# A recommender tower rewritten in units of 256 samples, with ten tables picked by one-hot matmuls and the pairs regrouped on chip

### What does this kernel compute?

```python
def reference(dense_ctx, ids, tbl_0, ..., tbl_26, W_top1, b_top1, W_top2, b_top2, W_top3):
    # e: 2048 samples x 27 features x 128, one row of each table per sample
    e = jnp.stack([tbl_0[ids[:, 0]], ..., tbl_26[ids[:, 26]]], axis=1)
    dot = jnp.einsum('bnd,bmd->bnm', e, e)
    idx = np.array([i * 27 + j for j in range(1, 27) for i in range(j)])
    z = dot.reshape(2048, 27 * 27)[:, idx]            # 351 pairs
    h = jnp.concatenate([z, dense_ctx], axis=1)       # 2048 x 367, dense_ctx has 16 columns
    h = jnp.maximum(h @ W_top1 + b_top1, 0.0)         # 367 -> 512
    h = jnp.maximum(h @ W_top2 + b_top2, 0.0)         # 512 -> 256
    return h @ W_top3                                 # 256 -> 1
```

### What was edited?

The kernel is rewritten. It works in eight units of 256 samples (two tiles) instead of four slabs of 512; the last unit's layers run in two trips of one tile. Tables 1 and 2 (1250 rows, ten chunks each) are picked too, so 17 features are gathered, and the picking matmuls are 256 samples wide. One-hots are made for half a feature at a time (four or five chunks) by one broadcast comparison, from ids that a DMA broadcasts to all partitions; the ring of one-hots holds three of these bunches. The dot products no longer go through DRAM: VectorE transposes them in blocks of 32 by 32, ScalarE packs the pairs of each anchor, and TensorE turns the 351 pairs of a tile in three transposes. `eT` is double-buffered, the dot products of a tile run during the next tile's step, and TensorE's steps are interleaved and unrolled, with no loop on any engine.

```diff
-TILE, TILES_PER_SLAB = 128, 4
-SLAB = TILE * TILES_PER_SLAB
-SLABS = SAMPLES // SLAB
+UNIT_TILES = 2
+UNIT = UNIT_TILES * TILE
+UNITS = SAMPLES // UNIT
...
-PICKED_ROWS = {5: 1000, 11: 1000, 15: 1000, 17: 1000, 18: 1000, 24: 1000, 25: 1000, 26: 1000}
+PICKED_ROWS = {5: 1000, 11: 1000, 15: 1000, 17: 1000, 18: 1000, 24: 1000, 25: 1000, 26: 1000, 1: 1250, 2: 1250}
...
-CHUNKS = [PICKED_ROWS[f] // CHUNK for f in PICKED]
+CHUNKS = [-(-PICKED_ROWS[f] // 128) for f in PICKED]
...
+BUNCHES = 2
+BUNCH = max(CHUNKS) // BUNCHES
+PER_TILE = NP * BUNCHES // UNIT_TILES
+EARLY = NP // 2 * BUNCHES
+BEFORE_DOTS = 4
+RING = 3
+ID_SLOTS = 4
+RAW = 4
...
+TRIPS = [(2 * u, 2 * u + 2) for u in range(UNITS - 1)] + [(TILES - 2, TILES - 1), (TILES - 1, TILES)]
...
+            for n in range(TILES):
+                if n < 2:
+                    pool.wait_ge(index_loaded[n], 16)
+                for a, f in enumerate(GATHERED):
+                    if n >= 2 and a % PER_BANK == 0:
+                        pool.wait_ge(turned_filled, NB * (n - 2) + a // PER_BANK + 1)
+                    pool.indirect_dma_start(
+                        rows[:, n % 2, a, :], None, tables[f],
+                        bass.IndirectOffsetOnAxis(ap=index[:, n, f:f + 1].bitcast(U32), axis=0),
+                    ).then_inc(gathered[n % 2][a // PER_BANK], 16)
...
+            def load_ids(i):
+                u, k = i // NP, i % NP
+                if i >= ID_SLOTS:
+                    sp.wait_ge(onehot_ready, BUNCHES * (i - ID_SLOTS + 1))
+                sp.dma_start(ids_of[:, i % ID_SLOTS, :],
+                             picked_ids[k:k + 1, u * UNIT:(u + 1) * UNIT].partition_broadcast(128)
+                             .rearrange("p o b -> p (o b)")).then_inc(ids_loaded[i % ID_SLOTS], 16)
...
-                to = grams if whole else last_grams[trip - WHOLE]
-                n = (t1 - t0) * TILE
-                each = n // GROUPS
-                for g in range(GROUPS):
-                    sp.dma_start(to[:, :, g * each:(g + 1) * each], z[g * 32:g * 32 + FEATURES, :, t0 * GROUP:t1 * GROUP])\
-                      .then_inc(grams_stored, 16)
...
-                sp.wait_ge(grams_stored, 16 * GRAM_STORES * (trip + 1))
-                for part in range(PARTS):
-                    i = part * ANCHORS
-                    src = bass.AP(to.tensor, (i * WRAPPED + i + 1) * n, [[(WRAPPED + 1) * n, ANCHORS], [n, SHIFTS], [1, n]])
-                    sp.dma_start(zT[0:PAIRS, part, cols], src).then_inc(zT_loaded, 16)
...
+            def pack(n):
+                act.wait_ge(dots_regrouped, n + 1)
+                if n >= 1:
+                    act.wait_ge(zturn_filled, n)
+                flat = pairs[:, :, :].rearrange("p j i -> p (j i)")
+                by_anchor = bass.AP(flat.tensor, flat.offset + GROUP,
+                                    [list(flat.ap[0]), [GROUP + 1, FEATURES], [GROUP, SHIFTS]])
+                nc.scalar.copy(packed[:, :, :], by_anchor).then_inc(pairs_packed, 1)
...
+            def copy_zT(n):
+                act.wait_ge(zturn_filled, n + 1)
+                if n >= ZT_TILES:
+                    act.wait_ge(layer_filled, MLP * (n // UNIT_TILES - 2) + H1C)
+                at = n % ZT_TILES * TILE
+                nc.scalar.copy(zT[0:PAIRS, :, at:at + TILE],
+                               zturn[0:PAIRS, 0:PARTS * TILE].rearrange("p (a b) -> p a b", a=PARTS))\
+                  .then_inc(zT_copied, 1)
...
+            def one_hots(i):
+                u, k, chunks = bunch(i)
+                n = len(chunks)
+                at = u * NP + k
+                if i % BUNCHES == 0:
+                    dve.wait_ge(ids_loaded[at % ID_SLOTS], 16 * (at // ID_SLOTS + 1))
+                if i >= RING:
+                    dve.wait_ge(onehot_used, i - RING + 1)
+                nc.vector.tensor_tensor(
+                    onehot[:, i % RING, 0:n, :],
+                    ids_of[:, at % ID_SLOTS, :].unsqueeze(1).to_broadcast([128, n, UNIT]),
+                    row_of[:, chunks.start:chunks.stop].unsqueeze(2).to_broadcast([128, n, UNIT]),
+                    ALU.is_equal).then_inc(onehot_ready, 1)
+
+            def split_low(k):
+                dve.wait_ge(hi_split, k + 1)
+                part = chunks_of(k)
+                nc.vector.tensor_tensor(lo[:, part], raw_of(k), hi[:, part].bitcast(F32),
+                                        ALU.subtract).then_inc(lo_split, 1)
+
+            def regroup(n):
+                dve.wait_ge(dots_filled, 2 * (n + 1))
+                if n >= 1:
+                    dve.wait_ge(pairs_packed, n)
+                by_pair = dots[:, :, 0:HALF * FEATURES].rearrange("p h (q j) -> p j h q", q=HALF)
+                nc.vector.transpose(pairs[:, 0:FEATURES, :].rearrange("p j (h q) -> p j h q", h=2), by_pair)
+                nc.vector.transpose(pairs[:, FEATURES:WRAPPED, :].rearrange("p j (h q) -> p j h q", h=2),
+                                    by_pair[:, 0:SHIFTS, :, :]).then_inc(dots_regrouped, 1)
...
+            at = NP * BUNCHES
+            for n in range(TILES):
+                upto = min(EARLY + PER_TILE * (n + 1) + BEFORE_DOTS + RING - 1, BUNCHES_IN_ALL)
+                while at < upto:
+                    one_hots(at)
+                    at += 1
+                regroup(n)
...
-            def spread_ids(s, k, first):
...
-                nc.tensor.matmul(idb[k % 2][0:CHUNK, :], spread[:, k * CHUNK:(k + 1) * CHUNK],
-                                 pids[:, bass.ds(s * SLAB, SLAB)], start=True, stop=True).then_inc(idb_filled, 1)
...
+            picks_done = [0]
+
+            def picks(count):
+                for i in range(picks_done[0], picks_done[0] + count):
+                    u, k, chunks = bunch(i)
+                    at = u * NP + k
+                    bank = pick[at % 2]
+                    if i % BUNCHES == 0 and at >= 2:
+                        pe.wait_ge(pick_copied, at - 1)
+                    if u == 0 and i % BUNCHES == 0:
+                        pe.wait_ge(lo_split, k + 1)
+                    pe.wait_ge(onehot_ready, i + 1)
+                    for c, chunk in enumerate(chunks):
+                        part = slice(chunk * DIM, (chunk + 1) * DIM)
+                        first = chunk == FIRST[k]
+                        last = chunk == FIRST[k] + CHUNKS[k] - 1
+                        nc.tensor.matmul(bank[:, 0:UNIT], hi[:, part], onehot[:, i % RING, c, :], start=first, stop=False)
+                        op = nc.tensor.matmul(bank[:, 0:UNIT], lo[:, part], onehot[:, i % RING, c, :], start=False, stop=last)
+                    op.then_inc(onehot_used, 1)
+                picks_done[0] += count
...
+            def turn_pairs(n):
+                pe.wait_ge(pairs_packed, n + 1)
+                if n >= 1:
+                    pe.wait_ge(zT_copied, n)
+                for part in range(PARTS):
+                    src = packed[:, part * ANCHORS:(part + 1) * ANCHORS, :].rearrange("p i k -> p (i k)")
+                    op = nc.tensor.transpose(zturn[0:PAIRS, part * TILE:(part + 1) * TILE], src, ident[:, :])
+                op.then_inc(zturn_filled, 1)
...
+            picks(EARLY)
+            pe.wait_ge(ident_loaded, 16)
+            for n in range(TILES - 1):
+                u = n // 2 - 1
+                turn_rows(n, 0)
+                picks(2)
+                if n % 2 == 1 and u >= 0:
+                    dense_layer(u, 1)
+                elif u >= 1:
+                    dense_layer(u - 1, 5)
+                turn_rows(n, 1)
+                if n >= 1:
+                    dot_products(n - 1, 0)
+                picks(2)
+                if n % 2 == 1 and u >= 0:
+                    dense_layer(u, 2)
+                elif u >= 1:
+                    dense_layer(u - 1, 6)
+                turn_rows(n, 2)
+                if n >= 1:
+                    dot_products(n - 1, 1)
+                picks(2)
+                if n % 2 == 1 and u >= 0:
+                    dense_layer(u, 3)
+                turn_rows(n, 3)
+                picks(2)
+                if n == 0:
+                    pe.wait_ge(weights_loaded, 16 * (PARTS + 4))
+                else:
+                    turn_pairs(n - 1)
+                if n % 2 == 1 and u >= 0:
+                    dense_layer(u, 4)
+                turn_rows(n, 4)
+                picks(2)
+                if n % 2 == 0 and u >= 0:
+                    dense_layer(u, 0)
...
```

More of the change, by code:

```diff
@@ L44 @@
 H1C, H2C = H1 // 128, H2 // 128
+MLP = H1C + H2C + 1
 PER_BANK = 4
@@ L48 @@
 NB = len(BANKFULS)
[L49 to L97, removed]
+TRIPS = [(2 * u, 2 * u + 2) for u in range(UNITS - 1)] + [(TILES - 2, TILES - 1), (TILES - 1, TILES)]
+WHOLE = UNITS - 1
+ZT_TILES = 4
 def first_layer_rows():
@@ L110, in first_layer_rows, with row_numbers, build @@
         dense += DENSE_IN[part]
[L111 to L130, removed]
+        rows += [-1] * (128 - PART_ROWS[part])
+    return np.array(rows)
+def row_numbers():
```

(251 more changed lines are left out.)

366 lines of the change are left out of this document (108 added, 258 removed).

### What does the profiler show before the change?

The page is one execution under the profiler, slowest core; times in us unless marked ns, Lnnn a source line. Parts: engine busy times, 40 slices in busy tenths (PEclk is TensorE's granted clock), DMA queues, the critical chain, the costliest instruction groups (busy, mean ns, idle before and its releaser), DMA issues.

```text
span 430.2 us, 12214 instructions
## 1 busy us (share of the span) xinstructions
PE 340.5 (79%) x5208; PEld 235.8 (55%) x5208; DVE 182.8 (43%) x290; ACT 153.0 (36%) x230; POOL 300.3 (70%) x308
## 2 busy tenths in 40 slices
PE   1968964979889954998998899989995178889546
PEld 0645743757657541665673566756644135457446
DVE  3864943546955940364450862744511101212100
ACT  2342435262432611644442435444432113234212
POOL 5887877777777777777777777777777777776000
PEclk9995998697969995999999899999998579999787
DMA  4442642222222564222223642222236522445030
GB/s 119 151 141 72 166 122 57 52 57 54 56 57 52 142 177 120 58 52 58 55 55 105 193 146 57 52 58 52 57 84 190 153 55 57 113 128 108 15 69 0
DMA packets 43449, 38.35 MB, mean 89 GB/s; under 512 B 21349, under 2 KB 36052, under 8 KB 43392
## 3 DMA queue, kind: packets, MB, share of 16 engines
q0 software_dynamic: 9728, 19.94, 18.2%
q1 hardware_dynamic: 33366, 17.46, 14.8%
q10 hardware_dynamic: 306, 0.20, 0.2%
HBM read 28.72 MB, written 8.86 MB: 87 GB/s over the span
## 4 chain that ended last, share of the span: by engine, by line
PE 47%; DMA 14%; ACT 10%; POOL 10%; issue 9%; SPq 7%; DVE 1%; POOLq 0%; ACTq 0%
PE pick L564 12%; PE pick L565 10%; PE dots L587 10%; POOL rows L254 10%; PE layer L614 8%; DMA grams<-z 6%; SPq L308 4%; ACT eT L377 4%; PE turned L539 3%; DMA zT<-grams 2%; ACT eT L370 2%; DMA rows<-in_tbl,index 2%; DMA b2s<-in_b 2%; PE idb L548 2%; ACT z L408 2%
## 5 line engine op out<-in xcount | busy, mean ns | idle before, releaser
L254 POOL DMA_INDIRECT rows<-in_tbl,index x304 | 300.1, 987 | 95.5 <-issue 91.7
L488 DVE TENSOR_SCALAR onehot<-idb,row_of 125x512 fp32r<-125x512 f32 x192 | 130.0, 744 | 122.7 <-PE pick L565 98.8
L564 PE MATMUL pick<-onehot,hi 125*128 125x512 f32 x224 | 98.8, 441 | 1.4 <-DVE onehot L488 1.0
L565 PE MATMUL pick<-onehot,lo 125*128 125x512 f32 x224 | 94.4, 421 | 0.0
L587 PE MATMUL dots<-eT 128*27 128x27 f32 x4096 | 59.3, 196 | 20.0 <-issue 13.3
L587 PEld LDWEIGHTS dots<-eT 128*27 128x27 f32 x4096 | 48.2, 106 | 36.1 <-issue 31.2
L539 PE MATMUL turned<-ident,rows 128*128 128x128 f32 x304 | 45.4, 286 | 23.4 <-ACT eT L370 15.1
L564 PEld LDWEIGHTS pick<-onehot,hi 125*128 125x128 f32 x224 | 46.6, 208 | 20.3 <-issue 5.9
L614 PE MATMUL layer<-zT,w1s 125*128 125x512 f32 (+5 forms) x90 | 42.2, 613 | 18.1 <-DMA zT<-grams 16.6
L539 PEld LDWEIGHTS turned<-ident,rows 128*128 128x128 f32 x304 | 34.9, 144 | 39.3 <-issue 21.8
L565 PEld LDWEIGHTS pick<-onehot,lo 125*128 125x128 f32 x224 | 46.7, 208 | 9.4
(11 more groups left out here) (43 smaller groups left out, 155.0 us busy)
## 6 DMA issues: line engine op xcount, KB each, us to landing
grams<-z SPq DMA_DIRECT2D x12, 540.0 KB
rows<-in_tbl,index POOLq DMA_INDIRECT x304
z<-in_tbl SPq DMA_DIRECT2D x8, 500.0 KB
zT<-grams SPq DMA_DIRECT2D x9, 234.0 KB
last_grams<-z SPq DMA_DIRECT2D x4, 270.0 KB
last_grams<-z SPq DMA_DIRECT2D x8, 135.0 KB
w2s<-in_w SPq DMA_DIRECT2D x1, 512.0 KB
w1s<-in_w SPq DMA_DIRECT2D x2, 250.0 KB
```

The lines of the kernel that those rows point to most:

```text
L254: pool.indirect_dma_start(rows[:, t % 2, a, :], None, tables[f], bass.IndirectOffsetOnAxis(ap=index[:, t, f:f + 1].bitcast(U32), axis=0),) ...
L488: nc.vector.tensor_scalar(onehot[:, i % RING, :], spread_out, row_of[:, i:i + 1], None, ALU.is_equal).then_inc(onehot_ready, 1)
L564: nc.tensor.matmul(bank[:, :], hi[:, part], onehot[:, i % RING, :], start=c == 0, stop=False)
L565: nc.tensor.matmul(bank[:, :], lo[:, part], onehot[:, i % RING, :], start=False, stop=c == CHUNKS[k] - 1).then_inc(onehot_used, 1)
```

### What were the times without the change?

| | before |
|---|---|
| time, median of 3 runs (us) | 432.39 (431.95 to 434.31) |
| the profiled execution, time / span (us) | 432.03 / 430.2 |
| TensorE busy | 340.5 us (79%) |
| TensorE weight loads busy | 235.8 us (55%) |
| VectorE busy | 182.8 us (43%) |
| ScalarE busy | 153.0 us (36%) |
| GpSimd busy | 300.3 us (70%), and 95.5 us idle before its gathers |
| granted TensorE clock, mean | 0.909 |
| chain that ended last | PE 47%, DMA 14%, ACT 10%, POOL 10%, issue 9%, SPq 7% |

### Faster or slower?

New time over old: 1.0267, so slower.

The changed kernel took 444.56 us (441.79 to 446.81, 4 runs) against 432.61 us (431.95 to 434.31) before: ratio 1.0267, 95% interval 1.0201 to 1.0333. It is slower, by 12 us. The profiled execution's span is 440.0 us.

A forecast was written before the change was run, and what follows sets the result against it. The prediction took TensorE to bound the kernel, above a GpSimd floor of 373 us: 390 us busy plus 22 us idle gave 412 us, with 384 to 440 at 8 in 10.

The forecast's parts named there:

- by the same 1.30 us 354 us, so GpSimd would end near 355: GpSimd's gathers: cut from 304 to 272 at an unchanged 1.30 us each, 354 us in all.
- TensorE sits above that floor.: Whole kernel: GpSimd's end near 355 us plus an 18 us tail gives 373 us; TensorE was expected to end later.
- TensorE's sum, 390 us busy: TensorE's busy time: 340 before, plus 62 picking, minus 18 for id spreading and row turns, plus 6 pair turns.
- the prediction's own formula: TensorE's picking: 1344 half-width matmuls with full-size weight loads, 0.13 us each, 175 us, 62 more than before.
- Most of TensorE's 90 us idle: TensorE's idle time: mostly gone with the DRAM trips (12.66 and 4.24 us), leaving 13 us at the start, 9 in the tail.
- the start: Beginning of the kernel, while the tables load: about 13 us of TensorE idle time stay.
- The tail of 18 us: From GpSimd's end to the kernel's end: about 18 us without DRAM, against 35 us behind the last gather before.
- The other side that the prediction named: Steps wait on three-bunch ring and VectorE regrouping (1.8 us, 16 tiles), first unit 10 us longer: 451 us; slower 0.17.

### Why was the prediction wrong?

The prediction was 412 us, a gain of 20; measured were 444.6, a loss of 12.

**The main cause.** The rewrite makes its one-hots by comparing two SBUF tensors on VectorE, where the kernel before, in all slabs but the first, compared ids in PSUM with one number per partition. A gather that GpSimd issues while such a comparison runs waits for its end, and takes up to 2.23 us instead of 0.94. The mean gather rose from 987 to 1173 ns, so 272 gathers took 404 us where 304 had taken 396, and TensorE waited 22.0 us for gathered rows. One more kernel showed it: with the row numbers, one operand of the comparison, read from PSUM, the mean gather took 953 ns and the kernel 404.9 us; a control, in which the same PSUM bank was freed and the operand left in SBUF, had 1199 ns and 447.5 us.

**The step that failed: "by the same 1.30 us 354 us, so GpSimd would end near 355".** The prediction took the price of a gather with its gap, 1.30 us, from the kernel before and carried it to a kernel in which VectorE's instructions read other memories. The period was 1.49 us, and the last gather started at 403.5 us, not 355. With the comparisons reading one operand from PSUM it started at 343.7 us. The trace before held a hint: in its first slab, where VectorE reads SBUF alone, gathers of 1.18 to 2.42 us stand beside its work, and in the later slabs, with the ids in PSUM, 74 gathers that lay wholly beside comparisons took 0.94 us in the mean. The prediction used the mean over both.

**"TensorE sits above that floor."** The prediction took 373 us, GpSimd's end plus a tail, as a floor and expected TensorE to set the time above it. Wrong as made. With half of the picking matmuls left out TensorE was busy 54 us less and the kernel took 438.0 us in its one run, 7 less: GpSimd paced it. In the changed kernel's trace the chain that ended last runs through the gathers up to 348 us. Once the gathers were undisturbed TensorE did set the time (80% of the chain that ended last).

**TensorE's sum, 390 us busy.** Too high by 26 us: it was 364.3. Picking matmuls of 256 columns came 0.12 us apart, not 0.13, which by the prediction's own formula is 13 us (an estimate, 1344 x 0.01). The granted clock was 0.953 against 0.909 before (1.2 instead of 2.4 GHz in 41 us of the span against 79), a gain that the sum, built on the old busy time, left out. How the 26 us divide was not measured. With undisturbed gathers busy time was 347.2 us at 0.987.

**"Most of TensorE's 90 us idle" would go, leaving 22.** 76 us stayed: 22.0 us of waits for gathered rows, which the prediction had not counted, 16 us in the first 40 (23.95 us busy; the prediction gave the start 13), and the rest in many short stops and in the tail. Even with undisturbed gathers 56.5 us stayed, so 22 was too small by itself; that there the two errors nearly cancel (390 + 22 = 412 forecast, 347 + 57 = 404 measured as span) is luck, not a better sum.

**The tail of 18 us** from the last gather to the end. It was 37. After the last gather began TensorE still had to finish the layers of two earlier trips before the last turns, which the prediction did not name.

**The other side that the prediction named**, a ring of only three bunches and slow regrouping at 1.8 us a tile, was not what happened. Regrouping took 1083 + 574 ns a tile as sized, and with VectorE's comparing nearly removed after the first unit the kernel took 395.8 us, 9 less than with the row numbers in PSUM. That the time came out close to that side's 451 us is luck: it had another cause.

**What the rewrite itself was worth.** With the one operand moved, it took 404.9 us against 434.0 for the kernel before, measured beside it, ratio 0.933. The rewrite as a whole did pay 29 us (how fewer gathers and no trip through DRAM share in them was not separated); the form of one VectorE instruction took more than all of it back.

The Trainium skill, on its page "SBUF — State Buffer", section "Who interferes with whom", says that a VectorE instruction with two SBUF inputs contends with a GpSimd instruction that reads SBUF, and one with at most one SBUF input, outside the two-port modes, does not. The runs agree on both: a mean gather of 1199 ns with two, 953 ns with one. In its section "SBUF: two separate sides" the same page of the Trainium skill says that whichever of the two starts first holds the shared ports for the whole instruction while the other is blocked. The traces agree for the gathers: in the changed kernel 106 of the 107 gathers over 0.99 us ended 0.81 to 0.83 us after the end of one comparison or subtraction. They waited for that instruction and not for the burst it stood in. The comparisons took 1221 ns in the control and 1212 with the row numbers in PSUM, so VectorE was hardly held up.

Comparisons of one SBUF tensor, a chunk at a time, would not have left the gathers alone: the first slab of the kernel before has them, and of the 7 gathers that lay wholly beside them 6 took 1.27 or 1.28 us and one 1.00. These comparisons took 489 ns in the mean, those of as many elements from PSUM 744; whether they ran in a two-port mode no trace says. Open is also what the half-width picking matmuls alone cost (not separated).

### What carries over to other kernels?

Before carrying the price of a GpSimd gather to a changed kernel, look at which operands VectorE's instructions beside it read: two tensors from SBUF doubled it, one of them moved to PSUM left it alone, and one tensor from SBUF alone was no safe form (1.28 us beside such comparisons in the kernel before). A mean over a whole trace hides this; take the price from gathers that lie beside the kind of instruction that the new kernel will run. When two engines are both nearly full, test which one paces by relieving one of them: what was taken here from the engine that did not pace came back as its waiting.

### What did the hardware show that was not expected?

- Beside comparisons of two SBUF operands gathers took up to 2.23 us; with one of the two operands in PSUM 103 gathers that lay wholly beside comparisons took 0.94 us each. VectorE's comparisons took 1221 and 1212 ns, nearly the same.
- In the changed kernel a stretched gather ends 0.81 to 0.83 us after the comparison that it waited for, so a burst of many comparisons costs each gather at most one of them, and longer comparisons need not cost more: beside those of 1.48 us most gathers took 1.09 or 1.10 us, beside those of 1.22 us often 1.93 to 1.98.
- One SBUF input can be enough: three gathers that met a VectorE copy of 1024 fp32 elements a partition from SBUF to SBUF (1.29 us), in the kernel before, took 1.79, 1.87 and 1.95 us.
- VectorE's transposes of the dot products out of PSUM (1083 ns for 864 elements a partition) did not stretch the gathers beside them: those that lay wholly beside one took 0.94 us.
- TensorE with fewer waits was also granted a higher clock (a mean of 0.987 against 0.958 in the control), and with more waits a lower one (0.898 with the low parts left out). The stretches at 1.2 GHz add up to 10.2, 37.5 and 88.7 us. Of the 44 us between the control and the kernel with the row numbers in PSUM, 14 were TensorE's busy time for the same work, about what the difference in clock gives by estimate (13).
- Picking matmuls of 256 fp32r columns ran 0.12 us apart, each with its own weight load, which shows 0.19 to 0.21 us in the traces and overlaps its neighbours.
